# A two-layer graph attention kernel: the first layer's transposes on two 64-row tiles, and its scores behind the odd step's transposes

**Trace summary.** How to read it: one execution, slowest core, us unless ns; L and a number is a source line. 1 busy time by engine, 2 the same in 40 slices (tenths; PEclk the granted TensorE clock), 3 DMA queues, 4 the chain that set the end, 5 groups by cost and what they waited for, 6 DMA issues and landing times.

```text
span 4784.2 us, 123487 instructions
## 1 busy us (share of the span) xinstructions
PE 4569.8 (96%) x44044; PEld 3896.9 (81%) x44044; DVE 3086.3 (65%) x5832; ACT 3134.9 (66%) x5965; POOL 1137.0 (24%) x1206
## 2 busy tenths in 40 slices
PE   2999999999999999999999999999999999999998
PEld 1888788878888788887888878888788887888877
DVE  2554876558764686646866468564785647856487
ACT  2663876549675596745967469574695737956388
POOL 1022420233202342023410234102431034310242
PEclk9999999999999999999999999999999999999999
DMA  7132121231202312023120231202312113113131
GB/s 276 44 122 49 49 72 31 118 69 37 71 28 114 69 37 75 24 113 73 41 68 24 113 80 40 66 21 111 82 43 66 68 59 89 44 58 115 28 74 58
DMA packets 112140, 337.10 MB, mean 70 GB/s; under 512 B 20416, under 2 KB 43584, under 8 KB 107968
## 3 DMA queue, kind: packets, MB, share of 16 engines
q1 hardware_dynamic: 101424, 305.66, 19.8%
q0 software_dynamic: 10128, 23.62, 2.3%
HBM read 236.01 MB, written 30.28 MB: 56 GB/s over the span
## 4 chain that ended last, share of the span: by engine, by line
issue 47%; PE 38%; POOL 8%; DMA 3%; DVE 2%; ACT 2%; SPq 1%; POOLq 0%; DVEq 0%; ACTq 0%
PE ps L1157 14%; PE ps L1140 9%; PE ps L1193 8%; POOL stat L505 2%; PE ps L1049 2%; PE ps L1051 2%; PE ps L1050 2%; DMA arena<-stg 1%; POOL O L754 1%; POOL X L743 1%; POOL X L750 1%; POOL stat L503 1%; SPq L412 1%; ACT arena L422 1%; ACT stg L829 0%
## 5 line engine op out<-in xcount | busy, mean ns | idle before, releaser
L1000 DVE CUSTOM_DVE_ANT_0 T<-ps,A 128x1024 f32<-128x1024 f32 x1184 | 1447.2, 1223 | 643.2 <-PE ps L1124 478.3
L887 ACT ACTIVATE T<-T,nmax 128x1024 f32<-128x1024 f32 x1264 | 1469.0, 1162 | 19.0 <-DVE nmax L1000 19.0
L1157 PE MATMUL ps<-ident,T 128*128 128x128 f32 x10112 | 1315.8, 274 | 1.4
L1157 PEld LDWEIGHTS ps<-ident,T 128*128 128x128 f32 x10112 | 1154.5, 141 | 198.5 <-issue 101.3
L875 ACT COPY PT<-ps 128x512 f32<-128x512 f32 x1280 | 748.6, 585 | 508.6 <-PE ps L1157 508.0
L1193 PE MATMUL ps<-PT,V 128*48 128x128 f32 (+1 forms) x20480 | 913.7, 275 | 5.8 <-DVE PT L1014 0.2
L1193 PEld LDWEIGHTS ps<-PT,V 128*48 128x48 f32 (+1 forms) x20480 | 752.3, 115 | 116.8 <-issue 87.7
L503 POOL TENSOR_TENSOR stat<-stat,small 128x1 f32<-128x1 f32 x256 | 68.2, 267 | 2326.4 <-ACT V L895 2012.5
L1140 PE MATMUL ps<-arena 96*128 96x512 f32 x1536 | 558.0, 445 | 24.1 <-DVE nmax L1000 22.8
L1014 DVE COPY PT<-ps 128x512 f32<-128x512 f32 x768 | 527.1, 686 | 31.2 <-PE ps L1157 31.2
L1124 PE MATMUL ps<-arena 48*128 48x512 f32 x3072 | 424.4, 408 | 0.0
(11 more groups left out here) (112 smaller groups left out, 6392.6 us busy)
## 6 DMA issues: line engine op xcount, KB each, us to landing
arena<-split_ff SPq DMA_DIRECT2D x96, 768.0 KB, 15.3
A<-in_adj SPq DMA_DIRECT2D x120, 512.0 KB, 3.6
wqk<-split_qk SPq DMA_DIRECT2D x100, 384.0 KB, 5.2
wv<-split_v SPq DMA_DIRECT2D x17, 1152.0 KB, 6.9
arena<-stg SPq DMA_DIRECT2D x120, 128.0 KB, 5.8
X<-in_x SPq DMA_DIRECT2D x72, 192.0 KB, 4.2
out<-O SPq DMA_DIRECT2D x64, 192.0 KB, 3.8
arena<-stg SPq DMA_DIRECT2D x160, 64.0 KB, 3.1
```

The source lines that it names most:

```text
L887: nc.scalar.activation(t_slot(l, s), t_slot(l, s), ACT.Exp, bias=nmax[:, t, h:h + 1], scale=-1.0, accum_out=rsum[:, t, h:h + 1]).then_inc( ...
L1000: nc.vector.tensor_tensor_reduce(t_slot(l, s).rearrange("p (a n) -> p a n", a=2), ps[:, 2 * (s % 2):2 * (s % 2) + 2, :], adj_rows(l, t).re ...
L1157: mm = pe.transpose(ps[:, t_bank(i, part), k * P:(k + 1) * P], t_slot(l, i)[:, kk * P:(kk + 1) * P], ident[:])
```

**Starting point.**

| | before |
|---|---|
| time, median of 3 runs | 4785.5 us |
| the profiled execution's own time | 4789.6 us |
| its span | 4784.2 us |
| busy TensorE, VectorE, ScalarE, GpSimd | 96%, 65%, 66%, 24% |
| TensorE's granted clock | 0.995 of full speed |
| first layer's score matmuls (L1124) | 3072, 424.4 us busy |
| transposes of probabilities (L1157), both layers | 10112 recorded, 1315.8 us busy |
| value products (L1193), both layers | 20480, 913.7 us busy |

**Computes.**

```python
# first layer, h = 8 heads, dh = 48
scores = jnp.einsum('bhqd,bhkd->bhqk', q, k) * scaling
scores = scores + attn_bias[:, None, :, :]
attn = jax.nn.softmax(scores, axis=-1)
ctx = jnp.einsum('bhij,bhjd->bhid', attn, v)
ctx = ctx.transpose(0, 2, 1, 3).reshape(b, n, d)
attn_out = ctx @ wo + bo
x = _rmsnorm(x + attn_out, alpha1, gamma1)
ff = jax.nn.silu(x @ w1 + b1) @ w2 + b2
x = _rmsnorm(x + ff, alpha2, gamma2)
...
# around the two layers
x = _layernorm(x + _L0_gnn_ref(x, adj, ...), axis=-1)
x = _layernorm(x + _L1_gnn_ref(x, adj, ...), axis=-1)
```

**Modification.** In the first layer each 128x128 transpose of a step becomes two of 64 queries, on the two row tiles of the array that the scores use. The upper 64 queries go to the step's first bank and the lower 64 to its second, so the two copies to SBUF now each take half of the queries of all eight key tiles (`pt_half`), where they took all queries of four key tiles. All waits of a step's transposes stand ahead of the first one. The scores of a pair, which stood ahead of the odd step's transposes, stand behind them, and the transpose of a finished group into bank 7 is split into two halves, one behind each 512-column chunk of the scores (`head_rows`). The even step's transposes and the value products keep their places behind that. The programs of VectorE and ScalarE keep their order, and the second layer is as it was.

```diff
--- before.py
+++ after.py
@@ -261,6 +261,7 @@
         pt_evacB = [sem("pt_evacB_vector"), sem("pt_evacB_scalar")]
         pv_ready = sem("pv_ready")
         ot_evac = sem("ot_evac")
+        ob_half = sem("ob_half")
         ob_ready = sem("ob_ready")
         recip_ready = sem("recip_ready")
         norm_done = sem("norm_done")
@@ -463,6 +464,13 @@
 
             return 4 + (2 * i + part) % 3
 
+        def pt_half(l, i, part):
+
+            dst, src = PT[:, pt_slot(i), :, :], ps[:, t_bank(i, part), :]
+            if l == 0:
+                return dst[:, :, part * 64:part * 64 + 64], src.rearrange("p (k q) -> p k q", k=QT)
+            return dst[:, part * 4:part * 4 + 4, :], src.rearrange("p (k q) -> p k q", k=4)
+
         def evacs_b(l, i, by):
 
             return sum(acts_b(l, j) == by for j in range(i))
@@ -872,13 +880,10 @@
 
                                 for q in range(2):
                                     wait_stacks(act, b, l, KT - 1, q)
-                            nc.scalar.copy(PT[:, pt_slot(i), 0:4, :], ps[:, t_bank(i, 0), :].rearrange("p (k q) -> p k q", k=4)
-                                           ).then_inc(pt_evacA, 1)
+                            nc.scalar.copy(*pt_half(l, i, 0)).then_inc(pt_evacA, 1)
                             if acts_b(l, i):
                                 act.wait_ge(pt_ready, b * 2 * NSTEP + 2 * (STEP0[l] + i) + 2)
-                                nc.scalar.copy(PT[:, pt_slot(i), 4:8, :],
-                                               ps[:, t_bank(i, 1), :].rearrange("p (k q) -> p k q", k=4)
-                                               ).then_inc(pt_evacB[1], 1)
+                                nc.scalar.copy(*pt_half(l, i, 1)).then_inc(pt_evacB[1], 1)
                         s = i + 2
                         if s < n:
                             t, h = s // HEADS[l], s % HEADS[l]
@@ -1011,9 +1016,7 @@
 
                                 for q in range(2):
                                     wait_stacks(dve, b, l, KT - 1, q)
-                            nc.vector.tensor_copy(PT[:, pt_slot(i), 4:8, :],
-                                                  ps[:, t_bank(i, 1), :].rearrange("p (k q) -> p k q", k=4)
-                                                  ).then_inc(pt_evacB[0], 1)
+                            nc.vector.tensor_copy(*pt_half(l, i, 1)).then_inc(pt_evacB[0], 1)
                         if i == n:
 
                             for k in range(KT):
@@ -1092,6 +1095,54 @@
                                            k == 0, k == KT - 1)
                 mm.then_inc(proj_ready, 1)
 
+            def pair_scores(b, s, c):
+
+                t, h = s // HEADS[0], s % HEADS[0]
+                if c == 0:
+                    if s >= 2:
+                        pe.wait_ge(sum_ready, b * NSTEP + s)
+                    if t == 0 and h < EXTRA:
+
+                        pe.wait_ge(proj_done, b * 2 * PROJ + done("qk", h + 1, 1))
+                    elif t == 0:
+
+                        for q in range(2):
+                            wait_stacks(pe, b, 0, KT - 1, q)
+                sl = slice(c * CH, (c + 1) * CH)
+                for p, (qp, kp) in enumerate(((0, 0), (1, 0), (0, 1))):
+                    for j in range(2):
+                        mm = pe.matmul(ps[:, 2 * j + c, :], half_rows(0, qp, h + j)[:, t * P:(t + 1) * P],
+                                       half_rows(1, kp, h + j)[:, sl], start=(p == 0), stop=(p == 2))
+                        if c == NC - 1 and p == 2:
+                            mm.then_inc(scores_ready, 1)
+
+            def head_rows(b, i, g, j):
+
+                at = slice(64 * j, 64 * j + 64)
+                if j == 0:
+                    wait_alone(pe, ot_evac, b * NGROUP + g + 1)
+                else:
+                    wait_alone(pe, ob_half, b * GROUPS[0] + g + 1)
+                pe.transpose(ps[:, 7, at], OT[at, g % 2, :], ident[at, at]).then_inc((ob_half, ob_ready)[j], 1)
+
+            def row_transposes(b, i):
+
+                for part in range(2):
+                    if 2 * i + part < 3:
+                        pe.wait_ge(proj_done, b * 2 * PROJ + 1 + last_in_bank(0, PROJ, t_bank(i, part)))
+                if i >= 2:
+                    wait_evac_b(pe, b, 0, i - 1, acts_b(0, i - 2))
+                if i >= 1:
+                    pe.wait_ge(pt_evacA, b * NSTEP + i)
+                wait_alone(pe, exp_ready, b * NSTEP + i + 1)
+                for k in range(QT):
+                    for j in range(2):
+                        at = slice(64 * j, 64 * j + 64)
+                        mm = pe.transpose(ps[:, t_bank(i, j), k * 64:(k + 1) * 64],
+                                          t_slot(0, i)[at, k * P:(k + 1) * P], ident[at, at])
+                        if k == QT - 1:
+                            mm.then_inc(pt_ready, 1)
+
             for n in range(KT):
                 project(0, 0, n)
 
@@ -1106,25 +1157,9 @@
                     pe.wait_ge(proj_done, b * 2 * PROJ + l * PROJ + 1 + max(last_in_bank(l, VLATE, a) for a in range(4)))
                     for i in range(-AHEAD, n + G + 2):
                         s = i + AHEAD
-                        if l == 0 and s < n and s % 2 == 0:
-                            t, h = s // HEADS[0], s % HEADS[0]
-                            if s >= 2:
-                                pe.wait_ge(sum_ready, b * NSTEP + s)
-                            if t == 0 and h < EXTRA:
-
-                                pe.wait_ge(proj_done, b * 2 * PROJ + done("qk", h + 1, 1))
-                            elif t == 0:
-
-                                for q in range(2):
-                                    wait_stacks(pe, b, 0, KT - 1, q)
+                        if l == 0 and i < 0 and s % 2 == 0:
                             for c in range(NC):
-                                sl = slice(c * CH, (c + 1) * CH)
-                                for p, (qp, kp) in enumerate(((0, 0), (1, 0), (0, 1))):
-                                    for j in range(2):
-                                        mm = pe.matmul(ps[:, 2 * j + c, :], half_rows(0, qp, h + j)[:, t * P:(t + 1) * P],
-                                                       half_rows(1, kp, h + j)[:, sl], start=(p == 0), stop=(p == 2))
-                                        if c == NC - 1 and p == 2:
-                                            mm.then_inc(scores_ready, 1)
+                                pair_scores(b, s, c)
                         if l == 1 and s < n:
                             t, h = s // HEADS[l], s % HEADS[l]
                             if s >= 2:
@@ -1142,7 +1177,9 @@
                             mm.then_inc(scores_ready, 1)
                         for v in PE_LATE[l].get(i, ()):
                             project(b, l, VLATE + v)
-                        if 0 <= i < n:
+                        if l == 0 and 0 <= i < n:
+                            row_transposes(b, i)
+                        if l == 1 and 0 <= i < n:
                             pe.wait_ge(exp_ready, b * NSTEP + STEP0[l] + i + 1)
                             for part in range(2):
                                 if 2 * i + part < 3:
@@ -1158,7 +1195,13 @@
                                                       t_slot(l, i)[:, kk * P:(kk + 1) * P], ident[:])
                                 mm.then_inc(pt_ready, 1)
                         g = copied_at(l, i)
-                        if g is not None:
+                        if l == 0 and i >= 0:
+                            for c in range(NC):
+                                if s < n and s % 2 == 0:
+                                    pair_scores(b, s, c)
+                                if g is not None:
+                                    head_rows(b, i, g, c)
+                        elif g is not None:
 
                             pe.wait_ge(ot_evac, b * NGROUP + GROUP0[l] + g + 1)
                             pe.transpose(ps[:, 7, 0:P], OT[:, g % 2, :], ident[:]).then_inc(ob_ready, 1)
```

**Outcome.** Slower: a run takes 3.2% more time than it did.

The changed kernel takes 4938.83 us (median of four runs, 4933.48 to 4943.54) against 4784.85 us before: a ratio of 1.0318, 95% interval 1.0306 to 1.0331. It is 154 us slower.

A forecast was written before the change was run, and what follows sets the result against it. TensorE, busy 96%, was taken as the bound, but the new cycle (1.88 + 0.55 + 1.23 + 0.06 + 2.36 = 6.08 us) includes VectorE's floor; 0.6 us over some 245 pairs adds 147 us: 4930 us, range 4865 to 5010.

The forecast's parts named there:

- The floor: First layer, last score product through VectorE's sum and scaling to the value products: at least 2.36 us, unchanged by the change.
- TensorE's idle time: First layer, per pair of steps after the change: TensorE idles about 1.2 us.
- The transposes' price: First layer, a step's 16 narrow transposes on two row tiles: 0.55 us, against some 0.94 us for eight wide ones.
- The scores and the half head transpose: First layer cycle: scores to their last start 1.23 us, plus 0.06 us for half of a head transpose.
- The switch of tilings: First layer on TensorE: one switch between tilings goes away as well; no separate size given.
- The total: Whole kernel: a pair 0.6 us longer, some 245 steady pairs of 256, so about 147 us longer.
- The other side: The scaling does not hold the value products: pair about 4.4 us, kernel near 4520 us; chance of faster 0.11.
- about 1.1 us of a pair off TensorE: First layer, TensorE alone: narrow transposes and one switch fewer save about 1.1 us a pair.

**Why the prediction was right, and which terms were off.**

**The main cause, in one sentence.** The value products of a group write the PSUM bank from which VectorE must first scale the previous group; VectorE's program does that scaling behind the even step's sum (the adding of the adjacency to a step's scores, with their maximum), the sum waits for the scores, and the change put the odd step's transposes ahead of the scores, so that their 0.49 us joined a cycle in which they had not stood. In the trace TensorE waits 1.4 us for that scaling in 232 places, 318.9 us in all. With only VectorE's scaling, and the reciprocal it needs, moved ahead of the sum, the changed kernel took 4622.18 us instead of 4938.83 us, and the 1.4 us were gone.

**The floor.** The prediction took 2.36 us from the last score product's start to the value products (sum, reciprocal, scaling, signals) and said that it would stay. It did: VectorE's stretch from the start of the sum to the end of the scaling is 1.60 us before and after, and the value products follow 0.15 us behind. Before, this time was filled with both steps' transposes and the head transpose between them, 2.0 us of TensorE's time from the first load to the value products, so the trace showed no wait for the scaling at all. The chain was already as long as the work beside it, and only the times of its two ends told so. TensorE's idle time was put at about 1.2 us a pair; the prediction's own terms make it 1.7 us (a pair 0.6 us longer with 1.1 us less work), and it measured 1.39 us. The forecast does not use that figure.

**The transposes' price.** The prediction estimated 0.55 us for a step's 16 narrow transposes from the spacing of small products in the second layer; it is 0.49 us to the next instruction's load, 31 ns from one to the next, or 61 ns for a pair on the two row tiles. The odd step's eight wide ones had taken 0.83 us to the next load (762.45 to 763.28 in the kernel before), where some 0.94 us was assumed:

```profile
762.45 0.86 PEld L1157 LDWEIGHTS ps<-ident,T 128*128 128x128 f32 x8 [0.36 <-issue]
...
763.28 0.14 PEld L1164 LDWEIGHTS ps<-ident,OT 128*128 128x128 f32 x1
```

The Trainium skill, page "TensorEngine Tiling (Array Packing)", section "Key Properties", says that different tiles can load weights and multiply in parallel; the trace agrees, since one load of 64x128 alone lasts 139 ns and 16 of them span 0.58 us, while eight loads of 128x128, 141 ns each, span 0.86 us.

**The scores and the half head transpose.** The prediction took 1.23 us from the scores' first load to their last start and 0.06 us for the half head transpose (the transpose of a finished group into bank 7) between their two chunks. From the first load to the sum it is 1.97 us against 1.85 us before (and 1.85 us again in the run with both half head transposes taken out from between the scores), so the insertion cost 0.12 us, twice the 0.06 us given. The two misses of 0.06 us cancel: 6.09 us a pair against 6.08 predicted.

**The switch of tilings.** The prediction said that one switch between tilings of the array goes as well. Part of that came. Before, weight loads stood still for 0.36 us between the scores and the odd transposes; after, the scores' loads follow the odd transposes' with no gap. But ahead of the even transposes the loads still stand 0.16 us behind the half head transpose, on the same row tiles, and with two half head transposes inside it the stretch of the scores takes 1.59 us (783.51 to 785.10), against 1.58 us before with its switch. What holds those 0.16 us was not isolated. The Trainium skill, page "TensorEngine Tiling (Array Packing)", section "Key Properties", says that a change of tiling mode drains TensorE. The traces fit that where the mode changes, with 0.07 us of idle weight loading (narrow transposes to value products, when nothing else holds these) to 0.36 us (scores to wide transposes); but the 0.16 us without a change show that idle weight loading alone does not prove a switch.

**The total.** The prediction forecast 147 us over 245 pairs at 0.60 us; the kernel lost 154 us. In the two profiled executions, whose spans differ by 156 us, the stretch from a graph's first to its last value products of the first layer takes 167.3 us before and 185.5 to 185.8 us after, 147 us over the eight graphs. That this is the forecast to the microsecond is in part luck, as the two misses of 0.06 us cancel. The other 9 us lie outside that stretch; what makes them stays open. The direction and the size stand on the same mechanism, and the order alone shows it once more: moved behind wide transposes, with nothing else changed, the scores made the kernel 241 us slower.

**The other side.** The prediction's strongest way to a faster kernel was that the scaling does not hold the value products, with 4.4 us a pair and 4520 us. As a condition it was the right one; its size was too good. With the scaling moved ahead of the sum, the pair is 4.74 us and the kernel 4622.18 us. This is the term that was mis-sized: the change was said to take about 1.1 us of a pair off TensorE, and with the wait gone the pair is only 0.74 us shorter than before. Without the wait the pair is 1.88 us of value products, 0.49 us of odd transposes, 1.59 us of scores with the half head transposes, and 0.78 us from the even transposes' first load to the value products. Both steps' transposes with the whole head transpose had taken 2.01 us, so all 0.74 us come from them and none from the scores' stretch. About 0.10 us of the 0.78 us is no work of TensorE but a rest of the wait: the products still start 0.15 us behind the end of the scaling, as they do in the changed kernel, and in the run with the scores put back ahead, where they start 0.31 us behind it, the same stretch took 0.68 us. So TensorE's own work fell by about 0.84 us a pair, an estimate from these two stretches. The miss did not touch the forecast, since TensorE's own work does not set the pair there.

**What the narrow transposes give by themselves.** With the scores put back ahead of both steps' transposes, the changed kernel took 4834.85 us, 1.1% more than the kernel before and 104 us less than with the new order. The floor took the whole gain, and, as its trace shows, a wait of 0.51 us for the copy of the odd step's first bank, which the even step needs and now asks for before its first transpose, took 0.17 us a pair beyond it.

**What to carry to other kernels.**

A chain through another engine can be exactly as long as the work that covers it and show no wait; before work is made cheaper or moved out of that window, measure the chain from its own start to its own end (here score product, sum, scaling, value product). When a cheaper instruction leaves the time worse, look at the new wait's releaser and at what stands ahead of the releaser in its engine's program: here the place of two instructions in VectorE's program was worth 317 us. Moving a producer later costs its delay in full if its consumer ends the cycle.

**What was not expected of the hardware.**

A transpose's weight load is shorter than that of a score product over the same 128 columns: 139 to 141 ns for 64x128 and 128x128 loads of transposes, 184 to 187 ns for 48x128 loads of scores. Between 64 and 128 rows of transposes the difference is 2 ns. What makes the scores' loads longer is open: the program gives them float32r operands and the transposes float32, and no run separates the type from the transposing. Narrow transposes went out 31 ns apart (783.02 to 783.51 for 16), with one load and one matmul each, so halving the columns of the identity and doubling the count still took 0.49 us to the next load where the eight wide ones took 0.83 us.
